# Row minima combined on GpSimd, and x1 made by TensorE and ScalarE

### Which function is being tuned?

```python
x = x + _L0_attn_a_ref(_layernorm(x), w_in, b_in, w_out, b_out)   # 2 x 2048 rows, 16 heads of 16
x = x + _L0_ffn_ref(_layernorm(x), W_fc, W_proj)                  # relu squared, 5 spiking steps
x = x + _L0_attn_b_ref(_layernorm(x), Wq, bq, Wk, bk, Wv, bv, temperature)
x = x + _L0_ffn_ref(_layernorm(x), W_fc, W_proj)
...
def _L0_attn_a_ref(x, w_in, b_in, w_out, b_out):
    x_proj = (x @ w_in.T + b_in).reshape(b, l, h, -1)
    q, k, v = jnp.split(x_proj, 3, axis=-1)
    att = jnp.einsum('blhd,bmhd->blmh', q, k) * scale
    att = jax.nn.softmax(att, axis=2)
    opt = jnp.einsum('blmh,blhd->blhd', att, v).reshape(b, l, d)
    return opt @ w_out.T + b_out
```

### What does the change do?

Both halves of a row are taken with the same constant, in plain order, and GpSimd writes the smaller of the two minima into a new tile, `low`, from which ScalarE takes the exponential's bias. GpSimd's program from the fourth iteration on is rewritten in 16 slots, one a row, each beginning with that minimum; its other work is spread over the slots. In the first attention TensorE adds the residual with an identity matmul into the bank of the output projection, ScalarE evicts the sum with its row sum, GpSimd scales that to minus the mean, ScalarE squares x1 about the mean with a sum, and GpSimd makes the reciprocal deviation and the norm. VectorE's add, statistics and mean of x1 are gone there. The tables move the steps by a few chunks.

```diff
-ALONE_WIDE = dict(turn_opt=8, out=[10, 10], turn_x2=11, kv=[13, 13, 15, 15], q=[18, 20],
+ALONE_WIDE = dict(turn_opt=7, out=[10, 10], turn_x2=11, kv=[13, 13, 15, 15], q=[18, 20],
...
-                  rec=4, add=10, stats_x1=14, mean_x1=15, stats_x2=1, mean_x2=5)
+                  rec=3, sum_x1=8, square_x1=12, stats_x2=1, mean_x2=5)
...
-                t, half = WIDE_SLOTS[c]
+                t, half = divmod(c, NCH)
...
-                                    mm(bank_f[:, D:2 * D], ones[:, :], bias[:, D:2 * D], start=False, stop=True).then_inc(oproj, 1)
+                                    mm(bank_f[:, D:2 * D], ones[:, :], bias[:, D:2 * D], start=False, stop=False)
+                                    pe.wait_ge(xv_loaded[1 - par], 32 * (i1 // 2 + 1))
+                                    mm(bank_f[:, D:2 * D], ident[:, :], xa[:, 1 - par, :], start=False, stop=True).then_inc(oproj, 1)
...
-            def stage_chunk(dst, src, top, start, done):
-
-                v.tensor_scalar(dst, src, -1.0, start, ALU.mult, ALU.min, accum_out=top).then_inc(done, 1)
+            def stage_chunk(dst, src, top, done):
+
+                v.tensor_scalar(dst, src, -1.0, INF, ALU.mult, ALU.min, accum_out=top).then_inc(done, 1)
...
-                if half == 1:
-                    dve.wait_ge(max_a, CPT * i + SLOT_OF[t, 0] + 1)
                 stage_chunk(stage_of(i, t)[:, half * CH:(half + 1) * CH], score_a(turn, c)[:, :], nmax[:, par, t, half:half + 1],
-                            nmax[:, par, t, 0:1] if half else INF, max_a)
+                            max_a)
...
-                        if c == at["add"]:
-                            dve.wait_ge(oproj, i1 + 1)
...
-                            v.tensor_tensor(xin[:, r1, :], bank_f[:, D:2 * D], xa[:, r1, :], ALU.add).then_inc(ffn_x1, 1)
-                        if c == at["stats_x1"]:
-                            ffn_stats_of(i1, r1, ffn_x1, i1 + 1)
-                        if c == at["mean_x1"]:
-                            ffn_mean(i1)
...
+            def sum_x1(n, r):
+
+                act.wait_ge(oproj, n + 1)
+                need(act, ffn_out, n - 1)
+                need(act, x1_centre, n)
+                a.activation(xin[:, r, :], bank_f[:, D:2 * D], ACT.Copy, accum_out=moments[:, 0:1]).then_inc(ffn_x1, 1)
+
+            def square_x1(n, r):
+
+                act.wait_ge(x1_centre, n + 1)
+                need(act, ffn_tr, n)
+                act.wait_ge(ffn_x1, n + 1)
+                a.activation(xn, xin[:, r, :], ACT.Square, bias=moments[:, 1:2], accum_out=moments[:, 2:3]).then_inc(x1_square, 1)
...
-                a.activation(row, row, ACT.Exp, bias=nmax[:, par, t, 1:2], scale=-1.0,
+                a.activation(row, row, ACT.Exp, bias=low[:, par, t:t + 1], scale=-1.0,
                              accum_out=esum[:, par, t, 0:1]).then_inc(done, 1)
...
-                    act.wait_ge(max_a, CPT * i + SLOT_OF[t, 1] + 1)
+                    act.wait_ge(low_a, H * (i - WIDE) + t + 1)
                     row_exp(stage_of(i, t), par, t, exp_a)
...
+            def centre_x1(n):
+
+                stand_alone(pool, (ffn_x1, n + 1))
+                g_.tensor_scalar(moments[:, 1:2], moments[:, 0:1], -1.0 / D, 0.0, ALU.mult, ALU.add).then_inc(x1_centre, 1)
+
+            def normalise_x1(n, r):
+
+                stand_alone(pool, (x1_square, n + 1))
+                g_.tensor_scalar(var[:, 0:1], moments[:, 2:3], 1.0 / D, EPS, ALU.mult, ALU.add).then_inc(ffn_step, 1)
...
+                g_.tensor_scalar(xn, xin[:, r, :], moments[:, 1:2], rstd[:, 0:1], ALU.add, ALU.mult).then_inc(ffn_xn, 1)
+
+            def lowest(t, par, done):
+
+                g_.tensor_scalar(low[:, par, t:t + 1], nmax[:, par, t, 0:1], nmax[:, par, t, 1:2], -INF, ALU.min, ALU.max) \
+                    .then_inc(done, 1)
...
+                for t in range(H):
+                    if i is not None:
+                        pool.wait_ge(max_a, CPT * i + NCH * t + 2)
+                        lowest(t, par, low_a)
+                    else:
+                        pool.wait_ge(max_b, NCH * t + 2)
+                        lowest(t, par, low_b)
...
+                    if t == 0:
+                        spikes(i2, i2, par, 1, 1)
+                    if t == 1:
+                        row_output(i1, 1 - par)
+                    if t == 2:
+                        normalise(i3, 1, qkv_mv, qkv_step, xn2, xout[:, 1 - par, :], qkv_tr, i3).then_inc(qkv_xn, 1)
+                    if 3 <= t <= 6:
+                        spikes(i2, i2, par, 2 * t - 4, 2 * t - 3)
+                    if t == 5:
+                        centre_x1(i1)
+                    if t == 7:
+                        normalise_x1(i1, 1 - par)
...
+                    if t == 10:
+                        square(i1, 0)
+                    if t == 11:
+                        square(i1, 1)
+                        spikes(i2, i2, par, LIF_OPS, LIF_OPS)
```

More of the change, by code:

```diff
@@ L80 @@
               take_q=[20, 20], relu=[19, 23], take_y=29,
-              rec=4, add=11, stats_x1=12, mean_x1=13, stats_x2=6, mean_x2=7)
-LATE_WIDE = dict(turn_opt=8, out=[11, 11], turn_x2=13, kv=[14, 14, 15, 16], q=[20, 22],
+              rec=4, sum_x1=12, square_x1=14, stats_x2=6, mean_x2=7)
+LATE_WIDE = dict(turn_opt=7, out=[11, 11], turn_x2=13, kv=[14, 14, 15, 16], q=[20, 22],
                  turn_x1=18, up=[20, 20, 21, 21, 24, 24, 24, 25], down=[27, 28, 28, 29, 29, 30, 30, 31],
@@ L85 @@
                  take_q=[20, 24], relu=[18, 22], take_y=28,
-                 rec=4, add=11, stats_x1=12, mean_x1=13, stats_x2=0, mean_x2=6)
-ALONE_WIDE = dict(turn_opt=8, out=[10, 10], turn_x2=11, kv=[13, 13, 15, 15], q=[18, 20],
+                 rec=3, sum_x1=10, square_x1=12, stats_x2=0, mean_x2=5)
+ALONE_WIDE = dict(turn_opt=7, out=[10, 10], turn_x2=11, kv=[13, 13, 15, 15], q=[18, 20],
                   turn_x1=19, up=[20, 21, 22, 22, 24, 24, 25, 25], down=[27, 28, 28, 29, 29, 30, 31, 31],
@@ L90 @@
                   take_q=[18, 28], relu=[18, 22], take_y=28,
-                  rec=4, add=10, stats_x1=14, mean_x1=15, stats_x2=1, mean_x2=5)
-END_WIDE = dict(turn_opt=9, out=[11, 12], turn_x2=13, kv=[14, 15, 16, 17], q=[19, 21],
+                  rec=3, sum_x1=8, square_x1=12, stats_x2=1, mean_x2=5)
+END_WIDE = dict(turn_opt=8, out=[11, 12], turn_x2=13, kv=[14, 15, 16, 17], q=[19, 21],
                 turn_x1=19, up=[20, 21, 22, 22, 24, 24, 25, 26], down=[27, 27, 28, 28, 29, 30, 31, 31],
@@ L95 @@
                 take_q=[20, 20], relu=[18, 22], take_y=28,
-                rec=4, add=12, stats_x1=13, mean_x1=14, stats_x2=6, mean_x2=7)
+                rec=3, sum_x1=10, square_x1=12, stats_x2=1, mean_x2=5)
 SLICE_EARLY = dict(stats=[14, 14], mean=16, norm=[25, 25])
@@ L114 @@
 CARRIED = [0, 0, 1, 1, 3, 3, 4, 4]
[L117 to L126, removed]
 INF = float(np.finfo(np.float32).max)
@@ L282, in build @@
         nrow = sb("nrow", [P, H])
+        low = sb("low", [P, 2, H])
+        moments = sb("moments", [P, 3])
         dlt = sb("dlt", [P, H, NCH])
@@ L318, in build @@
         xv_loaded = [sem(f"xv_loaded{r}") for r in range(2)]
-        scores_a, max_a, exp_a = sem("scores_a"), sem("max_a"), sem("exp_a")
+        scores_a, max_a, low_a, exp_a = (sem(n) for n in ("scores_a", "max_a", "low_a", "exp_a"))
         att_min, att_dlt, att_fac, att_sum, att_rec, att_opt = (
@@ L322, in build @@
         opt_tr, opt_T, oproj = sem("opt_tr"), sem("opt_T"), sem("oproj")
-        ffn_x1 = sem("ffn_x1")
+        ffn_x1, x1_centre, x1_square = (sem(n) for n in ("ffn_x1", "x1_centre", "x1_square"))
         ffn_stats, ffn_mv, ffn_xn, ffn_tr, ffn_xT = (sem(n) for n in ("ffn_stats", "ffn_mv", "ffn_xn", "ffn_tr", "ffn_xT"))
@@ L333, in build @@
         x2_loaded = sem("x2_loaded")
-        scores_b, max_b, exp_b = sem("scores_b"), sem("max_b"), sem("exp_b")
+        scores_b, max_b, low_b, exp_b = (sem(n) for n in ("scores_b", "max_b", "low_b", "exp_b"))
         w_rec, w_qw = sem("w_rec"), sem("w_qw")
@@ L617, in phase_a @@
                 if it == TPB - 1:
-                    sp.wait_ge(scores_a, CPT * it + SLOT_OF[KEPT - 1, 1] + 1)
+                    sp.wait_ge(scores_a, CPT * it + CPT // 2)
                     for (h0, h1), done in zip(MOVED, moved_keys):
@@ L900, in phase_a @@
                             for (h, _), done in zip(MOVED, moved_keys):
-                                if c == SLOT_OF[h, 0]:
+                                if c == NCH * h:
                                     pe.wait_ge(done, 128)
@@ L904, in phase_a @@
                         need(pe, exp_a if held < CPT * WIDE else max_a, held + 1)
-                        h, half = slot_at(i, c)
+                        h, half = divmod(c, NCH)
                         for k in range(CH // BANK):
@@ L1066, in ffn_mean @@
             def ffn_mean(n):
-                stand_alone(dve, (ffn_stats, n + 1), (ffn_xn, n))
+                stand_alone(dve, (ffn_stats, n + 1 - T), (ffn_xn, n))
```

(142 more changed lines are left out.)

8 lines of the change are left out of this document (removed).

### What did one profiled run look like?

How to read it: one execution, slowest core, us unless ns; L and a number is a source line. 1 busy time by engine, 2 the same in 40 slices (tenths; PEclk the granted TensorE clock), 3 DMA queues, 4 the chain that set the end, 5 groups by cost and what they waited for, 6 DMA issues and landing times. The chain is left out here.

```text
span 2632.6 us, 39693 instructions
## 1 busy us (share of the span) xinstructions
PE 2308.4 (88%) x12672; PEld 1097.4 (42%) x12672; DVE 2522.5 (96%) x4455; ACT 2328.2 (88%) x2718; POOL 1180.2 (45%) x1466
## 2 busy tenths in 40 slices
PE   5788888887887887788788999999999999999998
PEld 2245555543443443443342434444443443443444
DVE  5899999999999999999999999999999999999994
ACT  4898999999999999999998999999889899999994
POOL 0246666744554554554553233434434433443444
PEclk8799999999999999998999999999999999999999
DMA  7612223122411111101111111111111111111110
GB/s 214 133 49 61 73 55 85 53 71 69 112 35 45 38 30 45 45 23 44 48 44 53 40 44 45 40 37 48 43 31 49 45 34 44 45 38 40 47 29 17
DMA packets 191191, 140.82 MB, mean 53 GB/s; under 512 B 92419, under 2 KB 177925, under 8 KB 190982
## 3 DMA queue, kind: packets, MB, share of 16 engines
q1 hardware_dynamic: 190662, 137.69, 19.6%
q10 hardware_dynamic: 320, 0.59, 0.1%
HBM read 92.04 MB, written 41.94 MB: 51 GB/s over the span
## 5 line engine op out<-in xcount | busy, mean ns | idle before, releaser
L1359 ACT ACTIVATE big<-big,nmax 128x2048 f32<-128x2048 f32 x976 | 1950.4, 2000 | 142.4 <-DVE big L1104 136.4
L1104 DVE TENSOR_SCALAR_CACHE_REDUCE big<-score,nmax 128x1024 f32<-128x1024 f32 x976 | 1239.7, 1275 | 16.3 <-PE score L908 7.3
L1104 DVE TENSOR_SCALAR_CACHE_REDUCE big<-score 128x1024 f32<-128x1024 f32 x976 | 1180.4, 1213 | 9.9 <-PE score L839 8.2
L908 PE MATMUL score<-big,shared 128*128 128x512 bf16 x2048 | 641.8, 402 | 213.3 <-DVE big L1104 160.8
L839 PE MATMUL score<-shared 128*128 128x512 bf16 x2048 | 560.7, 383 | 30.9 <-DVE big L1104 26.2
L823 PE MATMUL bank_g<-big,qw 128*32 128x512 f32 x4096 | 492.9, 599 | 0.0
L908 PEld LDWEIGHTS score<-big,shared 128*128 128x128 bf16 x2048 | 152.9, 99 | 505.8 <-DVE big L1104 373.1
L839 PEld LDWEIGHTS score<-shared 128*128 128x128 bf16 x2048 | 160.2, 98 | 405.7 <-DVE big L1104 277.1
L798 PEld LDWEIGHTS bank_f<-norms,w_fc_sb 128*128 128x128 f32 x2048 | 276.6, 191 | 71.2 <-ACT hid L1336 24.4
L798 PE MATMUL bank_f<-norms,w_fc_sb 128*128 128x128 f32 x2048 | 290.7, 278 | 11.9 <-ACT hid L1336 7.6
L809 PE MATMUL bank_f<-w_proj_sb,hid 128*128 128x256 f32 x1024 | 274.2, 382 | 19.0 <-ACT hid L1336 18.9
(11 more groups left out here) (145 smaller groups left out, 1661.6 us busy)
## 6 DMA issues: line engine op xcount, KB each, us to landing
shared<-q_parts SPq DMA_DIRECT2D x256, 64.0 KB, 2.4
shared<-kb_parts SPq DMA_DIRECT2D x256, 64.0 KB, 2.3
shared<-vb_parts SPq DMA_DIRECT2D x256, 64.0 KB, 2.3
big<-k_parts SPq DMA_DIRECT2D x32, 256.0 KB, 8.7
kb_parts<-pieces SPq DMA_DIRECT2D x96, 64.0 KB, 1.6
vb_parts<-pieces SPq DMA_DIRECT2D x96, 64.0 KB, 1.6
shared<-in_x SPq DMA_DIRECT2D x32, 128.0 KB, 2.5
shared<-v_rows SPq DMA_DIRECT2D x32, 128.0 KB, 2.5
```

The costliest lines, as they stand in the source:

```text
L908: last = mm(score_a(turn, c)[:, k * BANK:(k + 1) * BANK], qstack[:, par, h, :], head_keys(b, h)[:, col:col + BANK], start=True, stop=True)
L1104: v.tensor_scalar(dst, src, -1.0, start, ALU.mult, ALU.min, accum_out=top).then_inc(done, 1)
L1359: a.activation(row, row, ACT.Exp, bias=nmax[:, par, t, 1:2], scale=-1.0, accum_out=esum[:, par, t, 0:1]).then_inc(done, 1)
```

### How fast was the old version?

| what | value |
| --- | --- |
| median of 3 runs | 2630.21 us |
| profiled execution, its own time | 2634.41 us |
| its span | 2632.6 us |
| VectorE busy | 2522.5 us, 96% |
| ScalarE busy | 2328.2 us, 88% |
| TensorE matmul busy | 2308.4 us, 88% |
| GpSimd busy | 1180.2 us, 45% |
| mean granted TensorE clock | 0.972 of full |
| VectorE, chunk with the pointer (L1104), 976 times | 1275 ns each |
| VectorE, chunk with the constant (L1104), 976 times | 1213 ns each |
| ScalarE, exponential of a row (L1359), 976 times | 2000 ns each, 142.4 us idle ahead of them |
| ScalarE, eviction of 128x256 (L1341) | 367 ns each |
| GpSimd, operation on one column (L1518) | 237 ns each |

### What did the forecast say?

VectorE was taken to bound the kernel; 29 tiles x 1.15 us plus 32 x 0.96 us, about 64 us, and a few more from the first tiles made 68 us saved: 2562 us, between 2540 and 2600.

### What happened to the run time?

New time over old: 0.9926, so faster.

The changed kernel takes 2611.84 us (median of 4 runs, 2610.37 to 2612.56) against 2630.91 us before (4 runs, 2628.84 to 2633.29): a ratio of 0.9926, 95% interval 0.9909 to 0.9944. It is faster, by 19 us and not by 68 us.

What follows compares the result with a forecast made beforehand.

Steps and rivals of the forecast that it cites:

- The price of the pointer: VectorE, second halves of rows: a constant instead of a pointer saves 0.06 us each, 0.96 us a tile, 58 us.
- The step that failed: Second attention: TensorE, its weight loads waiting 125.4 of 600 us for VectorE, can follow a tile 0.96 us shorter.
- Moving x1 off VectorE: First attention: VectorE loses residual add, statistics and mean, about 0.77 us a tile, 25 us over 32 tiles.
- a fuller ScalarE: First attention: two more passes and waits for GpSimd fill ScalarE, losing a third of the 1.73 us a tile.
- The strongest rival: Exponentials wait for GpSimd's queue, 0.15 us a row, 146 us against 83 saved: about 2693 us; slower given 0.09.

Runs made afterwards that it cites:

- spread products: The changed kernel with the second attention's sixteen products a tile placed one to a chunk instead of in pairs: 2650.21 us, ratio to before 1.0073.

### Why was the prediction wrong?

The forecast was 2562 us, between 2540 and 2600 us; measured were 2611.84 us. The direction was right and the size was not: 19 us came of 68 us. By the traces some 24 us of what failed to come are in the second attention, 12 us in tiles 4 to 11 of the first and 10 us ahead of them; the tiles from the twelfth on gave 23.3 us where 24 us were counted.

**The price of the pointer was right.** The starts of VectorE's instructions gave 0.96 us a tile for the 16 chunks that took their start value through a pointer. With half of the products' columns left out, so that TensorE was not in the way, a tile of the second attention took 38.12 us in the old form and 37.15 us in the new: 0.97 us.

**The main cause: in the second attention TensorE's products of the exponentials with q hold VectorE back, and most of what VectorE saved there came back as waiting.** The step that failed said that TensorE could follow a tile 0.96 us shorter, because its weight loads waited 125.4 of 600 us for VectorE. That wait is not slack. TensorE's weight loads run ahead of its matmuls, and their wait passes while earlier matmuls stream. The row to read was the matmuls' own wait, in the kernel before:

```profile
PE score L839 <- DVE big L1104: 7.8, 15, 0.5
```

7.8 us in 600 us, 0.5 us in a tile of 38.76 us. The matmuls were busy for 587.48 of the 600 us, 37.95 us of a tile, and the whole tile was forecast at 37.8 us. Of the 0.97 us a tile 0.25 us came: 6.8 us over the second attention and not 31 us. VectorE's waits for scores there went from 3.4 to 17.3 us in the same 600 us. With half of the products' columns left out TensorE had room and the whole 0.97 us appeared; the kernel before then took 38.12 us a tile, so TensorE had held it back by 0.64 us already. With the products placed one by one, which adds changes between scores and products at 0.23 us each, TensorE's matmuls never waited for VectorE, the tile went to 39.55 us, and the weight loads still "waited" 143.5 us. The Trainium skill, "TensorE: Matmul & The Clock Gate", section "Architectural detail: the array is 16× 32×32, not 1× 128×128", says that TensorE's queue can pull weight loads ahead of matmuls in flight; the trace agrees, by those 143.5 us beside no wait of a score matmul for VectorE. The Trainium skill's "Perfetto Trace Analysis", section "Identifying the Most-Contended Engine", has TensorE's headroom judged by MFU (the share of its peak arithmetic) and the busy share of weight loads, and not by that of matmuls. Here the weight loads were busy for 245.96 of 600 us and the matmuls for 587.48 us, and a quarter of the saving came: the measurement decides.

Whether it is the sum of TensorE's work or the order of its products that holds the tile at 38.51 us stays open. In the changed kernel TensorE's matmuls still waited 7.3 of 600 us for VectorE, once a tile and ahead of the products, while VectorE waited for TensorE three times a tile. Placing the products one by one changed the sum and the order together.

**Moving x1 off VectorE brought nothing, where about 20 us were counted on.** By itself it measured 2630.37 us, a ratio of 0.9994 (0.9984 to 1.0003), and the minima by themselves 2614.78 us, the whole gain within the spread. The forecast had a third of the saving lost to a fuller ScalarE; for most tiles from the twelfth on that was about right: 38.82 us fell to 37.53 us, 1.29 us of the 1.73 us that left VectorE, and ScalarE was busy for 36.22 us of such a tile, where 36.5 us were counted (its two new passes took 0.37 and 0.51 us, not 0.37 us each). The miss was to reckon the early tiles like the late ones. Ahead of the fourth tile, in the changed kernel, TensorE waits for the longer chain through ScalarE and GpSimd (waits from 130 to 200 us), a wait that neither the kernel before nor the one with the minima alone has there:

```profile
PE bank_f L668 <- POOL norms L1537: 4.8, 2, 2.4
```

The fourth tile started at 199.92 us and not at 194.05 us, and with x1 back on VectorE at 193.63 us. In tiles 4 to 11, where TensorE also makes projections and ScalarE evicts them, VectorE's saving did not come through either. Three such tiles (span; busy us of TensorE's matmuls, its weight loads, VectorE, ScalarE and GpSimd; granted clock, DMA share, GB/s): one before, one after, and one after with a stretch at half clock:

```profile
321.05:361.96 40.91, 34.94 (x171) 21.16 (x171) 40.40 (x77) 38.22 (x49) 27.16 (x32) 1.00 0.25 68
```

```profile
280.30:320.98 40.68, 34.93 (x173) 21.91 (x173) 38.98 (x76) 38.64 (x53) 30.78 (x48) 1.00 0.25 69
...
364.08:407.65 43.57, 37.95 (x173) 23.48 (x173) 39.06 (x74) 38.74 (x53) 30.78 (x48) 0.92 0.22 58
```

At full clock VectorE's busy time fell by 1.42 us and the tile by 0.23 us; VectorE's waits for scores grew from 0.5 to 1.6 us between these two. With the minima alone such a tile took 40.89 us and with x1 alone 40.75 us, so neither part came through here. That is why the 9 us forecast for these eight tiles did not come; that they got 3.2 us longer goes with TensorE's clock: a stretch at half clock lay in two of the eight before and in four after, and a tile with one took 42.3 to 43.9 us. Why there were more of them is not shown.

**GpSimd's queue cost little.** The strongest rival was that each exponential waits behind GpSimd's other work for its minimum, 0.15 us a row on average. The exponentials waited 72.6 us in all for the minima, 0.07 us a row, less than the 136.4 us that they had waited for VectorE, and with TensorE relieved the tile of the second attention reached VectorE's own work of 37.15 us with all minima on GpSimd.

**What stays open** is the first attention's exact share. Its program is the same in the changed kernel and in those with half and with spread products, yet its tiles 12 to 32 took 792.39, 802.38 and 799.56 us in the three profiled runs, against 815.69 us before. The difference goes with the granted clock. Of the tiles 13 to 31, 1, 11 and 8 had a stretch at half clock; without one a tile took 37.5 to 37.6 us, with one 38.2 to 39.1 us, but for two of 37.57 us. Two of them, from the run with half products:

```profile
731.64:770.74 39.10, 32.22 (x144) 17.83 (x143) 37.62 (x70) 36.30 (x47) 23.56 (x42) 0.91 0.15 40
...
809.45:847.01 37.56, 29.47 (x144) 16.36 (x143) 37.44 (x70) 36.22 (x47) 23.50 (x42) 1.00 0.15 39
```

In the kernel before 15 of these 19 tiles had such a stretch, and all 19 took 38.8 us. The profiled run of the changed kernel is the one with the fewest. But its four runs, at mean clocks of 0.969 to 0.981 over the whole program, lay within 2.2 us of each other, so what the clock costs the whole kernel is not settled.

### What carries over to other kernels?

Before a saving on the busiest engine is counted, read how long the next engine's matmuls themselves wait for it, stage by stage, and not how long its weight loads wait. In the second attention that was 0.5 us a tile, and 0.25 us came. It is no promise either: in tiles 4 to 11 of the first attention the matmuls waited 34.2 us for VectorE before the change (195 to 530 us), over 4 us a tile, and at full clock 0.2 us came, as VectorE waited for scores elsewhere in the tile. A saving per tile is not multiplied over tiles of another stage: the same 0.96 us was worth 0.97 us, 0.25 us or nothing by what else the tile held. Before a small operation is moved to two other engines, follow the chain that it starts, in the stage with the least slack.

### What did the runs show of the hardware?

TensorE pays for a change between bf16 scores on 128 columns of the array and fp32 products on 32: 0.23 us for a group of each more, in a stretch where it waited for nothing. Dealing the same products out evenly made the kernel 38 us slower than keeping them in pairs (2650.21 against 2611.84 us).

The pointer as second operand of VectorE's negate-and-minimum costs 0.06 us a chunk of 1024: 1275 against 1213 ns, over 976 chunks each, and 0.97 us a tile of 16 in the pair of kernels where VectorE waited for nothing.

In the first attention TensorE's granted clock fell to half for a few microseconds now and then. In one tile of the changed kernel it fell at the end of a stretch in which its matmuls had waited 0.54, 0.54 and 0.87 us for VectorE (320.6 to 323.7 us). Here are 2 us ahead of it and 2 us inside it, and then 2 us in which it rose again and VectorE, without scores, was not busy at all:

```profile
320.00:322.00 2.00, 1.18 (x5) 0.19 (x4) 2.00 (x3) 1.50 (x2) 1.22 (x4) 1.00 0.39 131
...
326.00:328.00 2.00, 2.00 (x6) 0.76 (x6) 1.21 (x3) 1.24 (x2) 1.20 (x4) 0.50 0.87 241
...
330.00:332.00 2.00, 2.00 (x9) 1.26 (x9) 0.00 (x0) 1.40 (x2) 1.66 (x4) 0.89 0.44 99
```

In the later tiles of the kernel before such stretches cost nothing visible (0.95 over 700 to 1300 us, tiles of 38.82 us); with the x1 part alone and the same mean clock of 0.95, tiles of 38.1 and 39.7 us stood side by side, at clocks of 0.96 and 0.87.
